# End of the delta-rule attention group by group: scaling from PSUM, norm, addition and the next norm's statistics per two token tiles

### Which function is being tuned?

```
x = x + _layernorm(_L0_attn_ref(_layernorm(x)))      # time mixing with a recurrence
x = x + _layernorm(_L0_ffn_ref(_layernorm(x)))       # experts choose tokens
x = x + _layernorm(_L1_attn_ref(_layernorm(x)))      # delta-rule attention, 16 heads of 16
x = x + _layernorm(_L1_ffn_ref(_layernorm(x)))       # shared and routed experts
# third layer, its end (o from the chunked delta rule):
o = o * rsqrt(mean(o * o over each head) + 1e-5) * onorm_w
return o.reshape(B, T, H * dv) @ Wo
# fourth layer, its beginning: g = x @ sw1.T; u = x @ sw2.T; silu(g) * u @ sw3.T; routed experts on the same x
```

### Which lines change?

The order of the end of attention changes on three engines, the output rows are no longer copied before scaling, and norm, addition and the next norm's statistics are done by group.

1. `scale_rows` reads the output from PSUM and writes `o`; ScalarE's copy is gone, `keep_o` becomes `square_o`. TensorE's `by_query` of group g waits for the scaled rows of group g-2 (`on_ready`) where it waited for copy and square.
2. After the loop TensorE does group 3's attention products first, then the transposes and projections. Each group after the first has an output bank of its own (0, 1, 2).
3. The projections stay in PSUM. VectorE's `stats_y(g)` takes statistics and aggregates of the group's two tiles from the bank, ScalarE's `root_y` the root, VectorE's `inverse_y` the reciprocal and a shift (minus mean times inverse), ScalarE's `normalize_y` writes the two normalized tiles to SBUF (Identity with scale and bias), and VectorE's `add_y` adds them to `x` and takes statistics and aggregates of the new `x` in a second `Norm` (`core.norm_after`).
4. The mixture begins with the root of those aggregates. VectorE then normalizes the four even tiles and ScalarE the four odd ones; ScalarE's four weight groups and the router copy come behind that. TensorE's transposes of a sequence wait for two tiles of each engine.

The diff, without renamings and declarations of semaphores:

```diff
@@ delta_attention
-        WS_BANK, O_BANKS, OUT_BANKS = 4, (5, 6), (7, 7, 7, 4)
+        shift = sb("y_shift", [P, NT])
+        WS_BANK, O_BANKS, OUT_BANKS = 4, (5, 6), (7, 0, 1, 2)
+        after = core.norm_after
+        tiles_of = [[b * TB + g for b in range(B)] for g in range(GROUPS)]
...
@@ TensorE
                     if q == 0 and g >= 2:
-                        pe.wait_ge(o_kept, g - 1)
-                        pe.wait_ge(squared, g - 1)
+                        pe.wait_ge(on_ready, g - 1)
...
                 def turn(g):
                     pe.wait_ge(on_ready, g + 1)
-                    if 0 < g < GROUPS - 1:
-                        pe.wait_ge(y_kept, g)
...
                 for q in range(G):
                     by_query(3, q)
-                turn(1)
-                project(1)
                 for h in range(HH):
                     by_attention(3, h)
+                turn(1)
                 turn(2)
+                project(1)
+                turn(3)
                 project(2)
-                turn(3)
                 project(3)
@@ ScalarE
-                def keep_o(g):
+                def square_o(g):
                     act.wait_ge(au_done, g + 1)
                     if g >= 2:
                         act.wait_ge(ms_ready, g - 1)
                     a(osq[:, g % 2], ps[:, O_BANKS[g % 2], :], ACT.Square).then_inc(squared, 1)
-                    if g >= 2:
-                        act.wait_ge(o_turned, g - 1)
-                    nc.scalar.copy(o[:, g % 2], ps[:, O_BANKS[g % 2], :]).then_inc(o_kept, 1)
...
-                def keep_y(g):
-                    act.wait_ge(wo_done, g + 1)
-                    nc.scalar.copy(y.rearrange("p (b t) d -> p b t d", b=B)[:, :, g],
-                                   ps[:, OUT_BANKS[g], :].rearrange("p (b d) -> p b d", b=B)).then_inc(y_kept, 1)
+                def root_y(g):
+                    act.wait_ge(y_var, g + 1)
+                    a(by_group(norm.std)[:, :, g], by_group(norm.mv)[:, :, g, 1], ACT.Sqrt, bias=core.ln_eps[:]) \
+                        .then_inc(y_std, 1)
+
+                def normalize_y(g):
+                    act.wait_ge(y_inverse, g + 1)
+                    for b, t in enumerate(tiles_of[g]):
+                        a(y[:, t], ps[:, OUT_BANKS[g], b * D:(b + 1) * D], ACT.Identity, bias=shift[:, t:t + 1],
+                          scale=norm.inv[:, t:t + 1]).then_inc(y_normed, 1)
...
-                keep_y(0)
+                square_o(2)
+                root(2)
                 keep_turned(1)
-                keep_o(2)
-                keep_y(1)
-                root(2)
-                keep_o(3)
+                square_o(3)
+                root_y(0)
                 keep_turned(2)
-                keep_y(2)
                 root(3)
+                normalize_y(0)
                 keep_turned(3)
-                keep_y(3)
-                norm.on_act(act, core.ln_eps[:])
+                root_y(1)
+                normalize_y(1)
+                root_y(2)
+                normalize_y(2)
+                root_y(3)
+                normalize_y(3)
@@ VectorE
                 def scale_rows(g):
                     dve.wait_ge(ms_root, g + 1)
                     link(V.reciprocal(ms[:, g], ms[:, g]))
-                    dve.wait_ge(o_kept, g + 1)
-                    rows = o[:, g % 2].rearrange("p (h e) -> p h e", e=DK)
-                    V.tensor_tensor(rows, rows, ms[:, g].unsqueeze(2).to_broadcast([P, G * HH, DK]), ALU.mult) \
+                    if g >= 2:
+                        dve.wait_ge(o_turned, g - 1)
+                    V.tensor_tensor(o[:, g % 2].rearrange("p (h e) -> p h e", e=DK),
+                                    ps[:, O_BANKS[g % 2], :].rearrange("p (h e) -> p h e", e=DK),
+                                    ms[:, g].unsqueeze(2).to_broadcast([P, G * HH, DK]), ALU.mult) \
                         .then_inc(on_ready, 1)
 
-                def stats(g):
-                    dve.wait_ge(y_kept, g + 1)
-                    for b in range(B):
-                        norm.tile_stats(y, b * TB + g)
+                def stats_y(g):
+                    dve.wait_ge(wo_done, g + 1)
+                    for b, t in enumerate(tiles_of[g]):
+                        last = V.bn_stats(norm.stats[:, t, :], ps[:, OUT_BANKS[g], b * D:(b + 1) * D])
+                    link(last)
+                    for t in tiles_of[g]:
+                        last = V.bn_aggr(norm.mv[:, t, :], norm.stats[:, t, :])
+                    last.then_inc(y_var, 1)
+
+                def inverse_y(g):
+                    dve.wait_ge(y_std, g + 1)
+                    link(V.reciprocal(by_group(norm.inv)[:, :, g], by_group(norm.std)[:, :, g]))
+                    V.scalar_tensor_tensor(by_group(shift)[:, :, g], by_group(norm.mv)[:, :, g, 0], -1.0,
+                                           by_group(norm.inv)[:, :, g], ALU.mult, ALU.mult).then_inc(y_inverse, 1)
+
+                def add_y(g):
+                    for b, t in enumerate(tiles_of[g]):
+                        dve.wait_ge(y_normed, B * g + b + 1)
+                        last = V.tensor_tensor(x[:, t], x[:, t], y[:, t], ALU.add)
+                    link(last)
+                    for t in tiles_of[g]:
+                        last = after.tile_stats(x, t)
+                    link(last)
+                    for t in tiles_of[g]:
+                        last = V.bn_aggr(after.mv[:, t, :], after.stats[:, t, :])
+                    return last
...
-                stats(0)
                 sums(2)
-                stats(1)
+                stats_y(0)
                 scale_rows(2)
                 sums(3)
-                stats(2)
+                inverse_y(0)
                 scale_rows(3)
-                link(norm.on_dve(dve, link, y, y, order=[b * TB + 3 for b in range(B)],
-                                 arrived=lambda t: dve.wait_ge(y_kept, GROUPS)))
-                link(V.tensor_tensor(x[:], x[:], y, ALU.add))
+                add_y(0)
+                stats_y(1)
+                inverse_y(1)
+                stats_y(2)
+                add_y(1)
+                inverse_y(2)
+                stats_y(3)
+                add_y(2)
+                inverse_y(3)
+                link(add_y(3))
@@ expert_mixture, TensorE
-                pe.wait_ge(xm_ready, 1)
                 pe.wait_ge(router_kept, 1)
                 for b in range(B):
+                    pe.wait_ge(xm_ready, (b + 1) * TB // 2)
+                    pe.wait_ge(xm_on_act, (b + 1) * TB // 2)
                     for c in range(C):
@@ expert_mixture, ScalarE
-                high_weights(0)
-                high_weights(1)
-                norm.on_act(act, core.ln_eps[:])
-                for n in range(2, FIRST):
+                a(after.std[:], after.mv[:, :, 1], ACT.Sqrt, bias=core.ln_eps[:]).then_inc(after.std_ready, 1)
+                act.wait_ge(after_inverse, 1)
+                for t in range(1, NT, 2):
+                    a(xm[:, t], x[:, t], ACT.Identity, bias=after_shift[:, t:t + 1], scale=after.inv[:, t:t + 1]) \
+                        .then_inc(xm_on_act, 1)
+                for n in range(FIRST):
                     high_weights(n)
                 act.wait_ge(router_turned, 1)
@@ expert_mixture, VectorE
-                norm.on_dve(dve, link, x, xm).then_inc(xm_ready, 1)
+                after.inverse_std(dve, link)
+                V.scalar_tensor_tensor(after_shift[:], after.mv[:, :, 0], -1.0, after.inv[:], ALU.mult, ALU.mult) \
+                    .then_inc(after_inverse, 1)
+                for t in range(0, NT, 2):
+                    V.tensor_scalar(xm[:, t, :], x[:, t, :], after.mv[:, t, 0:1], after.inv[:, t:t + 1],
+                                    ALU.subtract, ALU.mult).then_inc(xm_ready, 1)
```

More of the change, by code:

```diff
@@ L1129, in state_before, with by_group @@
             return states[:, n % STATES]
+        def by_group(ap):
+            if len(ap.shape) == 3:
+                return ap[:].rearrange("p (b t) w -> p b t w", b=B)
+            return ap[:].rearrange("p (b t) -> p b t", b=B)
         def kept(eng, by_parity, p):
@@ L1396, in _ @@
                     if n in (8, 12):
-                        keep_o(n // GROUP - 2)
+                        square_o(n // GROUP - 2)
                     if n in (9, 13):
@@ L1599, in expert_mixture @@
         y = xm
+        after, after_inverse, xm_on_act = core.norm_after, sem("ln_after_inverse"), sem("xm_on_act")
         xm_ready, xm_turned, xm_kept = sem("xm_ready"), sem("xm_turned"), sem("xm_kept")
@@ L1925, in sandwich @@
         core.norm = Norm(core)
+        core.norm_after = Norm(core, "ln_after")
         core.dve_count = [0]
```

19 lines of the change are left out of this document (10 added, 9 removed).

### What does the profiler show before the change?

How to read it: one execution, slowest core, us unless ns; L and a number is a source line. 1 busy time by engine, 2 the same in 40 slices (tenths; PEclk the granted TensorE clock), 3 DMA queues, 4 the chain that set the end, 5 groups by cost and what they waited for, 6 DMA issues and landing times. The chain is left out here.

```text
span 528.4 us, 10193 instructions
## 1 busy us (share of the span) xinstructions
PE 373.3 (71%) x4268; PEld 289.0 (55%) x4268; DVE 325.3 (62%) x635; ACT 221.0 (42%) x395; POOL 108.5 (21%) x124
## 2 busy tenths in 40 slices
PE   2999547772699867610107799960899999999990
PEld 1543436572558844410106545540788888888880
DVE  5899975796833676699995367538576411311226
ACT  2799402190135785231223256632674423232230
POOL 4580000000000105700000200000023465334640
PEclk9999868795699998855558959986789999999996
DMA  7100008600000000000000000000004400000002
GB/s 227 47 2 0 0 0 274 205 1 0 0 0 5 4 2 2 2 0 0 0 0 2 4 2 4 2 2 1 1 0 162 160 1 1 0 2 0 1 2 79
DMA packets 12490, 15.83 MB, mean 30 GB/s; under 512 B 2046, under 2 KB 10644, under 8 KB 12444
## 3 DMA queue, kind: packets, MB, share of 16 engines
q1 hardware_dynamic: 12444, 15.18, 8.8%
HBM read 14.09 MB, written 1.08 MB: 29 GB/s over the span
## 5 line engine op out<-in xcount | busy, mean ns | idle before, releaser
L1879 DVE TENSOR_TENSOR third<-third,ps 128x512 f32<-128x512 f32 x32 | 22.0, 687 | 85.2 <-PE ps L1698 79.3
L1817 POOL TENSOR_TENSOR hidden_r<-third,hidden_r 128x512 fp32r<-128x512 f32 x31 | 41.9, 1351 | 148.4 <-ACT hidden_r L1769 148.4
L1714 PEld LDWEIGHTS ps<-down_r,hidden_r 128*128 128x128 f32 x384 | 49.2, 188 | 3.2 <-POOL hidden_r L1817 0.9
L1714 PE MATMUL ps<-down_r,hidden_r 128*128 128x256 f32 x384 | 50.3, 281 | 0.7 <-POOL hidden_r L1817 0.7
L1698 PE MATMUL ps<-xm_r,gate_r 128*128 128x512 f32 x192 | 50.3, 398 | 0.1
L1698 PE MATMUL ps<-xm_r,up_r 128*128 128x512 f32 x192 | 50.0, 397 | 0.0
L1769 ACT CAST hidden_r<-third 128x512 fp32r<-128x512 f32 x32 | 19.9, 622 | 59.2 <-PE ps L1714 59.2
L1164 PE MATMUL ps<-ident,area 128*128 128x128 f32 x32 | 8.4, 414 | 49.4 <-DVE area L1457 49.4
L1698 PEld LDWEIGHTS ps<-xm_r,up_r 128*128 128x128 f32 x192 | 36.9, 192 | 7.8
L1698 PEld LDWEIGHTS ps<-xm_r,gate_r 128*128 128x128 f32 x192 | 34.8, 192 | 6.3 <-issue 0.5
L1326 ACT ACTIVATE area<-ps,own_side 128x512 f32<-128x512 f32 (+1 forms) x16 | 15.9, 1106 | 44.5 <-PE ps L1164 44.5
(11 more groups left out here) (278 smaller groups left out, 830.6 us busy)
## 6 DMA issues: line engine op xcount, KB each, us to landing
stored<-share_dram SPq DMA_DIRECT2D x8, 512.0 KB, 5.2
stored<-in_L_ffn_sw_dram SPq DMA_DIRECT2D x3, 1024.0 KB
stored<-in_L_ffn_w_dram SPq DMA_DIRECT2D x1, 2048.0 KB
x<-L_attn_hidden_state_dram SPq DMA_DIRECT2D x4, 256.0 KB, 3.5
out_dram<-x SPq DMA_DIRECT2D x4, 256.0 KB, 2.4
w_nat<-in_L_attn_Wk_dram SPq DMA_DIRECT2D x1, 256.0 KB, 2.9
w_nat<-in_L_attn_Wv_dram SPq DMA_DIRECT2D x1, 256.0 KB, 3.2
w_nat<-in_L_attn_Wr_dram SPq DMA_DIRECT2D x1, 256.0 KB, 4.4
```

The costliest lines, as they stand in the source:

```text
L1714: last = nc.tensor.matmul(ps[:, t // 2, t % 2 * D:(t % 2 + 1) * D], hidden_r[:, n % 2, hp, t * P:(t + 1) * P], down_r[:, wp, a, :], start= ...
L1817: nc.gpsimd.tensor_tensor(hidden_r[:, n % 2, LO, :], hidden[:, n % 4, :], hidden_r[:, n % 2, HI, :], ALU.subtract).then_inc(hidden_lo, 1)
L1879: V.tensor_tensor(hidden[:, n % 4, :], gated[:, n % 2, :], ps[:, 4 + 2 * (n % 2) + 1, :], ALU.mult) \
```

### How long did it take before?

| | |
|---|---|
| timed runs | 530.36 us median of 3 (528.34 to 531.09) |
| the profiled execution | 530.1 us, span 528.4 us |
| TensorE busy | 373.3 us, 71% of the span |
| VectorE busy | 325.3 us, 62% |
| ScalarE busy | 221.0 us, 42% |
| GpSimd busy | 108.5 us, 21% |
| mean granted TensorE clock | 0.857 of full speed |

### What did the forecast say?

TensorE, busy from the first mixture matmul at 375.37 us, bounds the end, so gains lie ahead of it: 6.7 (attention's end) + 1.85 (head) = 8.55 us, giving 521.5 or 521.8, taken as 521.7 us; range 519.0 to 525.0.

### Faster or slower?

Change in run time: -1.7%.

| | before | after |
|---|---|---|
| median of the timed runs | 529.88 us of 4 (528.34 to 531.09) | 520.65 us of 4 (520.14 to 522.52) |
| profiled execution, its span | 530.1 us, 528.4 us | 521.06 us, 519.2 us |
| mean granted TensorE clock | 0.857 | 0.866 |

The ratio is 0.983, with a 95% interval of 0.981 to 0.986: 9 us faster, where 8.6 us were forecast (521.7 us, 519.0 to 525.0). The two spans differ by 9.1 us. The table cuts them at four events: TensorE begins group 3's query products; the scaled rows of group 3 are done; attention's last VectorE instruction ends (E); TensorE begins the first up-matmul of the mixture. What follows is called the rest; it goes by the span's end, and is given to 0.1 us.

What follows compares the result with a forecast made beforehand.

Steps and rivals of the forecast that it cites:

- The order: End of attention: group 3's scaled rows done at 345.5 us instead of 351.59, 6.1 us sooner.
- The tail: From group 3's scaled rows to attention's end: 12.1 us where it was 12.7, next block's statistics included.
- the 0.5 named as a sign of error: End of attention: forecast wrong if VectorE waits for ScalarE over 0.5 us in groups 1 and 2.
- The head: Mixture's start: transposes begin at E+5.5, held by the router copy; first up-matmul at E+9.2 instead of E+11.08, 1.85 us less.
- The chances counted as faster: Whole kernel: forecast, both clock cases and half the handover case, 0.93 for faster by more than 2.65 us.
- Removed: eight statistics and aggregates, 3.4 us: Mixture's head: VectorE sheds this 3.4 us and half of its 2.67 us of normalizations.
- The rest: From first up-matmul to the end: only shifts, as long as before within 1.5 us.
- the third rival: Mixture: the low clock stretch behind the score step falls away, 1.5 us of work regained, 520.2 us; chance 0.10.
- The removed copies: Loop: ScalarE's output-row copies save 0.6 us each at steps 8 and 12, counted as nothing, since VectorE and TensorE set the pace.
- Tables: ScalarE: alternating roots and Identity loads nine tables at 1.28 us, 11.5 us in all, giving 533.2 us; chance 0.03.
- TensorE's clock in the tail: End of attention: clock falls at the third transposes, projections end later, end moves about 1.8 us, 523.5 us; chance 0.10.
- Dear handovers: End of attention: some twenty ScalarE-VectorE handovers at 0.3 us leave about 3 us of gain, 527.4 us or more; chance 0.05.

Runs made afterwards that it cites:

- e3: The changed kernel with TensorE's old order at the end of attention, group 1's transposes and projection ahead of group 3's attention products: 522.63 us, ratio 0.984.
- e6: The kernel before with only the new order: lists of TensorE, ScalarE and VectorE and an output bank per group: 522.92 us, ratio 0.981.
- e5: The changed kernel without statistics of the new x by group and with the mixture's old head: 518.52 us, ratio 0.976.
- e2: The changed kernel with ScalarE's router copy moved ahead of its four normalizations, directly behind the mixture's root: 522.08 us, ratio 0.984.
- e4: The changed kernel with ScalarE's copy of the output rows put back and scaling from SBUF: 520.99 us, ratio 0.982.
- e10: e5 with 704 unused bytes a partition, so that the mixture's tiles lie 1024 bytes behind their place in before: 518.42 us, ratio 0.977.
- e12: e10 with normalization split five to three, ScalarE's weights and router copy first, first residues on GpSimd, 24 identity transposes on TensorE: 516.02 us, ratio 0.971.
- e13: e12 with less padding, so that the mixture's up, down, input and hidden tiles start at multiples of 512 bytes: 517.28 us, ratio 0.976.
- e7: The changed kernel with the additions of groups 0 to 2 on GpSimd, VectorE keeping statistics and the last addition: 520.75 us, ratio 0.979.
- e11: e2 with fourteen unread identity transposes on TensorE, seven ahead of the mixture's transposes and seven behind them: 518.75 us, ratio 0.980.

### Why was the prediction right, step by step?

**The order: right.** Scaled rows came at 6.25 us where the walk through the three engines gave 6.39 (345.5 less 339.11), 6.23 us sooner than before; prices from single rows and 0.04 us handovers were enough. e3 and e6 show that it is the order that does it: the three lists, with the banks that they need, give 6.0 of the 6.2 us, and TensorE's list alone is worth 2.04.

**The tail: right in size.** 11.80 us for 12.1. The 0.3 us are overlaps of VectorE instructions that the forecast named and left out. Prices without a row held: statistics from PSUM 0.73 a pair (0.75 taken), ScalarE's normalizations 1.01 (1.08). VectorE's waits for ScalarE stayed at 0.36 us in group 1, below the 0.5 named as a sign of error, and 0.63 in group 3, foreseen as uncovered.

**The head: right.** Transposes at E+5.56 (5.5), released by the router copy, 3.67 us long, first up-matmul at E+9.01 (9.2). As it is written the sum gives E+5.66 (3.35+2.15+0.16); the 5.5 contains overlaps of 0.1 us between ScalarE's instructions that it doesn't name, and they were there. The chances counted as faster add up to 0.945, not 0.93.

**Where its reasoning failed: what is a gain.** Its step "Removed: eight statistics and aggregates, 3.4 us" sits beside a tail in which "the next block's statistics are now inside it", and the two were never set against each other. Its own prices, 4 x (0.75+0.22+0.06) = 4.1 us, said that the merge pays more than it takes back, more so as "not all of that comes through". e5 measured it: 3.97 paid, 1.96 back, a loss of 2.0. With the copy moved as in e2 a loss of about 0.8 is left (25.80 us from query products to first up-matmul, against 25.05). The sum was right since both ends stood in it; the reason a reader would take from it, that merging helps, was wrong.

**The rest: within 1.5 us once, and not for nothing.** It was +1.5 in the profiled execution and +2.1 in the second, which is outside the 1.5 that the prediction allowed. The address of the tiles accounts for 2.0 of it, a term that the sum lacks. The first execution got some back: the low stretch behind the score step, which came again in the second, was absent there (and in e4):

```profile
372.00:374.00 2.00, 2.00 (x11) 1.00 0.00 0
```

So the third rival did happen in that one execution. The stretch comes and goes between executions of the same kernel; what sets it is open. A part of what it gave went again in a wait of TensorE's for the shares, 0.55 us. The start of the span, 1.43 us shorter, made up for the longer rest, and the runs don't tell that from chance (337.68 and 340.21 in the two executions of after). So that the total came within 0.6 us of the sum is in part luck: the parts that repeat give 7.1 us, where 8.55 were summed. The removed copies, which the sum held at nothing in the loop, are worth nothing in the tail by e4; in the loop no run shows their worth.

**The other rivals.** Tables: ScalarE goes from roots to Identity and back with no load up to 367.56 us, as the Trainium skill has it ("ScalarE: Activation LUTs", Table sets). TensorE's clock in the tail: 1.81 us a projection, so it didn't fall there. Dear handovers: none; root to reciprocal took 0.03 us (346.63+0.30 to 346.96). The dearer PSUM source of the Trainium skill ("VectorE: DVE Perf Modes", TRN2 errata) doesn't show: the multiply takes 0.69 us and one tile's statistics 0.42 us from either memory.

### What carries over to other kernels?

Where engines hand work to each other by hand-written lists, first write down what the last group waits for: the new order of three lists alone gave 6.85 us, and its median can't be told from that of the whole rewrite, in which a gain of 4.4 us was all but spent again on moved statistics (2.0) and moved tiles (2.0). Work that is moved from a stage with spare engines into one where one engine is late must be priced in both places, and the saving only counts up to the next thing that is late, here a 0.16 us copy. New small tiles ahead of large ones are an edit of the large ones too: compare the time of one repeated step before and after.

### What did the runs show of the hardware?

**Place of operands in SBUF.** Same instructions, same clock, a matmul step of 24 in 4.14, 4.18 or 4.22 us, by the start address of its tiles alone. Start bytes in each partition, where `gate_r` is the first weight tile and `hidden_r` the activations:

| | `gate_r` | `hidden_r` | step |
|---|---|---|---|
| before | 102752 | 219328 | 4.14 us |
| after | 103072 | 219680 | 4.22 us |
| e10, e12 | 103776 | 220352 | 4.14 us |
| e13 | 103424 | 220160 | 4.18 us |

e10 and before differ by 1024 bytes in all tiles. Which tile matters and by what rule is open.

**Small VectorE instructions behind GpSimd.** Two shifts in e7, which take 0.16 us alone, ended 0.02 us behind the GpSimd additions that had started ahead of them. In e12 the shift ended at 357.62, and the first of the two residues in the row from 356.33 at 357.59. This agrees with the Trainium skill ("SBUF — State Buffer", Who interferes with whom): two engines share a port pair that one holds for a whole instruction, and VectorE wants it when it reads two SBUF inputs. The same section counts `tensor_scalar`, which the normalizations are, among the operations that can take the pair, though they read one tensor. In e12 the first of five, with a residue on GpSimd running, took 1.42 us and ended 0.15 us behind it; the four after it took 0.40 each.

**A clock that comes late costs in the matmuls behind.** In e2 and e11 the up-matmuls follow an idle of 1.57 and 1.70 us; where TensorE had been kept busy ahead of its transposes the first six took 1.61 us at 1.00 of the clock, where it had not, 2.90 us at 0.50, in one execution of each.
